# One cosine product in four moved from GpSimd to VectorE in the rotary step of an eight-core transformer kernel

**Trace summary.** How to read it: one execution, slowest core, us unless ns; L and a number is a source line. 1 busy time by engine, 2 the same in 40 slices (tenths; PEclk the granted TensorE clock), 3 DMA queues, 4 the chain that set the end, 5 groups by cost and what they waited for, 6 DMA issues and landing times.

```text
span 342.8 us, 11593 instructions; the slowest of 8 cores (334.0 to 342.8 us)
## 1 busy us (share of the span) xinstructions
PE 296.7 (87%) x4797; PEld 249.3 (73%) x4797; DVE 226.4 (66%) x473; ACT 238.4 (70%) x470; POOL 198.4 (58%) x190
## 2 busy tenths in 40 slices
PE   8985899878969989798888979898888989888796
PEld 7864899767857777677676867777766776777695
DVE  2659311372874878787788868787796877787723
ACT  3032256432635898988989899888988999787725
POOL 2139022200795959687695959869595977739000
PEclk9999699998978999999999999999999999999999
DMA  5698970330150157543667257553475461412400
GB/s 135 123 180 274 278 207 3 92 94 0 47 126 2 65 126 218 144 155 89 165 156 202 86 137 200 154 160 92 107 213 132 135 156 36 116 29 74 116 4 15
DMA packets 37793, 41.50 MB, mean 121 GB/s; under 512 B 14873, under 2 KB 24942, under 8 KB 36974
## 3 DMA queue, kind: packets, MB, share of 16 engines
q1 hardware_dynamic: 37732, 40.77, 44.9%
q10 hardware_dynamic: 10, 0.00, 0.0%
HBM read 34.24 MB, written 6.52 MB: 119 GB/s over the span
## 4 chain that ended last, share of the span: by engine, by line
PE 48%; ACT 16%; issue 14%; DVE 11%; POOL 10%; DMA 1%; ACTq 0%; POOLq 0%; DVEq 0%
PE bank L803 6%; POOL rt L1612 5%; ACT L931 3%; PE bank L724 3%; POOL w_lo L1588 3%; PE pair L772 3%; PE bank L605 3%; PE bank L758 2%; PE bank L698 2%; PE bank L781 2%; PE pair L605 2%; PE pair L749 2%; DVE p L1446 2%; PE bank L702 2%; PE bank L699 2%
## 5 line engine op out<-in xcount | busy, mean ns | idle before, releaser
L1588 POOL TENSOR_TENSOR w_lo<-w_raw,w_hi 128x512 fp32r<-128x512 f32 x36 | 46.1, 1281 | 62.2 <-ACT w_hi L943 62.1
L1612 POOL TENSOR_TENSOR rt<-raw,rot 128x512 f32<-128x512 f32 x48 | 67.3, 1408 | 11.7 <-ACT raw L1027 11.0
L1618 POOL TENSOR_TENSOR rt<-rt,t 128x512 f32<-128x512 f32 x48 | 70.0, 1470 | 1.9
L1427 DVE SCALAR_TENSOR_TENSOR rt<-rn,rt 128x512 f32<-128x512 f32 x48 | 39.4, 820 | 4.2 <-POOL rt L1618 3.8
L1413 DVE TENSOR_TENSOR t<-bank,rot 128x512 f32<-128x512 f32 x48 | 31.9, 686 | 5.6 <-ACT raw L1027 5.4
L1027 ACT ACTIVATE raw<-bank 128x512 f32<-128x512 f32 x48 | 27.4, 603 | 8.0 <-PE bank L702 7.4
L698 PE MATMUL bank<-w_hi,x_parts 128*128 128x512 f32 x72 | 32.2, 447 | 0.0
L1420 DVE TENSOR_REDUCE rn<-sq 128x16 f32<-128x1024 f32 x24 | 29.1, 1212 | 2.0 <-ACT sq L1034 2.0
L724 PE MATMUL bank<-const,rt 128*128 128x128 f32 x192 | 27.6, 277 | 3.2 <-DVE rt L1427 3.2
L702 PE MATMUL bank<-w_hi,x_parts 128*128 128x512 f32 x72 | 28.4, 394 | 0.0
L699 PE MATMUL bank<-w_lo,x_parts 128*128 128x512 f32 x72 | 28.2, 392 | 0.0
(11 more groups left out here) (247 smaller groups left out, 661.7 us busy)
## 6 DMA issues: line engine op xcount, KB each, us to landing
v<-v_rows SPq DMA_DIRECT2D x36, 260.0 KB, 4.8
v_rows<-vn SPq DMA_DIRECT2D x24, 260.0 KB, 2.2
w_raw<-in_L_ffn_Wqkv_dram SPq DMA_DIRECT2D x6, 1024.0 KB, 5.5
w_raw<-in_L_ffn_Wqkv_dram SPq DMA_DIRECT2D x12, 256.0 KB, 6.7
wo<-in_L_ffn_Wo_dram SPq DMA_DIRECT2D x6, 512.0 KB
v<-v_rows SPq DMA_DIRECT2D x12, 195.0 KB, 3.5
w_in<-in_L_ffn_W_in_dram SPq DMA_DIRECT2D x2, 1024.0 KB, 15.8
w<-in_L_ffn_W_dram SPq DMA_DIRECT2D x6, 341.0 KB
```

What stands on the lines that cost most here:

```text
L1427: dve.scalar_tensor_tensor(out=x, in0=rn, scalar=MOST, in1=x, op0=ALU.min, op1=ALU.mult)\
L1588: pool.tensor_tensor(k.w_lo[l % 2][:, i, :], k.w_raw[:, i, :], k.w_hi[l % 2][:, i, :], ALU.subtract)\
L1612: pool.tensor_tensor(heads(k.rt[:, chunk(n)]), heads(k.raw[:, chunk(n)]), cosv, ALU.mult)\
L1618: pool.tensor_tensor(k.rt[:, chunk(n)], k.rt[:, chunk(n)], k.t2[:, chunk(n)], ALU.add)\
```

**Old kernel.**

- time, median of 3 runs: 352.85 us (350.14 to 356.59)
- time of the profiled execution: 344.05 us
- its span on the slowest core: 342.8 us (the eight cores: 334.0 to 342.8)
- TensorE busy: 296.7 us, 87% of the span
- ScalarE busy: 238.4 us, 70%
- VectorE busy: 226.4 us, 66%
- GpSimd busy: 198.4 us, 58%
- 209 to 252 us: TensorE, ScalarE, VectorE, GpSimd busy: 37.90, 38.49, 34.33, 34.09 of 43.00 us

**Reference program.**

```python
DIM = 128; DEPTH = 6; HEADS = 16; DIM_HEAD = 64; WINDOW = 32; INNER = 1024

def attn_layer(x, Wqkv, qs, ksc, Wo):          # x: 256 tokens x 128 on each core
    q, k, v = jnp.split(x @ Wqkv, 3, -1)        # each 1024 wide, then split into heads
    q = l2norm(q) * qs
    k = l2norm(k) * ksc
    q = q * cos * scale + rotate_half(q) * sin * scale
    k = k * cos * inv + rotate_half(k) * sin * inv
    out = local_attention(q, k, v)              # windows of 32 tokens
    return out @ Wo

x = x + attn_layer(shift_tokens(x), ...)
x = x + ffn_layer(shift_tokens(x), ...)
```

**Patch.** For chunk 0 of every unit the cosine product is made on VectorE. It reads the projection's bank directly, ahead of the sine product of the same chunk. GpSimd keeps the products of chunks 1, 2 and 3 and all four adds. A new semaphore, `rot_dve`, tells GpSimd's add of chunk 0 that the product is there, and VectorE waits for the last unit's transpose before it writes `rt`. ScalarE no longer waits for a cosine product before it overwrites chunk 0 of `raw`. The slot tables of all engines are replaced by new ones. A unit never goes back in its own list, so a step's slot is the largest number up to it, and most of the order of the work stays as it was.

```diff
@@ the slot tables, GpSimd's as an example
-POOL_AT = (dict(cos0=40, cos1=11, add0=1, add1=29, cos2=66, add2=65, cos3=38, add3=57, lo0=132, lo1=21, lo2=52),
-           dict(cos0=61, cos1=98, add0=35, add1=42, cos2=49, add2=92, cos3=22, add3=18, lo0=39, lo1=34, lo2=32))
+POOL_AT = (dict(cos1=123, add0=45, add1=71, cos2=58, add2=4, cos3=33, add3=68, lo0=116, lo1=69, lo2=44),
+           dict(cos1=56, add0=74, add1=0, cos2=40, add2=44, cos3=54, add3=4, lo0=36, lo1=66, lo2=25))
@@
 QK_CHUNKS = 4
+BY_DVE = (0,)
+BY_POOL = tuple(n for n in range(QK_CHUNKS) if n not in BY_DVE)
@@ ScalarE, raw(n)
-            if v:
-                act.wait_ge(s["rot_cos"], QK_CHUNKS * (v - 1) + n + 1)
+            if v and n in BY_POOL:
+                act.wait_ge(s["rot_cos"], len(BY_POOL) * (v - 1) + BY_POOL.index(n) + 1)
@@ VectorE, rotate(n)
             raw = k.one.at["qk", QK_CHUNKS * v + n]
+            if n in BY_DVE:
+                if v:
+                    dve.wait_ge(s["pe_qkT"], QK_EVACS * (v - 1) + n + 1)
+                cosv = k.rot[:, l, 2 * (n % 2), c, :].unsqueeze(1).to_broadcast([P, HEADS // 2, DH])
+                dve.tensor_tensor(heads(k.rt[:, chunk(n)]), heads(raw), cosv, ALU.mult).then_inc(s["rot_dve"], 1)
             dve.tensor_tensor(pairs(k.t2[:, chunk(n)]), pairs(raw)[:, :, ::-1, :], sinv,
                               ALU.mult).then_inc(s["rot_sin"], 1)
@@ GpSimd, rotate_add(n)
-            pool.wait_ge(s["rot_cos"], QK_CHUNKS * v + n + 1)
+            if n in BY_DVE:
+                pool.wait_ge(s["rot_dve"], len(BY_DVE) * v + BY_DVE.index(n) + 1)
+            else:
+                pool.wait_ge(s["rot_cos"], len(BY_POOL) * v + BY_POOL.index(n) + 1)
@@ GpSimd, unit(v)
-        yield from t.to("cos0")
-        rotate(0)
         yield from t.to("cos1")
         rotate(1)
```

More of the change, by code:

```diff
@@ L197 @@
-SP_AT = (dict(st0=68, st1=4, pair0=0, pair1=40, w_proj=88, w_rest=29, out=249),
-         dict(st0=6, st1=0, pair0=100, pair1=67, w_proj=106, w_rest=67, out=195))
+PE_AT = (dict(qk0=18, qk1=9, v0=34, qk2=4, qk3=29, v1=39, tqk0=47, tqk1=34, tqk2=55, s0=27, tqk3=72, s1=82,
+              tp0=92, a0=106, tp1=112, a1=119, to0=89, to1=0, wo0=19, wo1=125, xc=148, var=143, up0=161, up1=103,
+              up2=92, down0=174, down1=135, down2=173, out=240),
+         dict(qk0=0, qk1=16, v0=30, qk2=31, qk3=28, v1=0, tqk0=54, tqk1=43, tqk2=63, s0=8, tqk3=80, s1=99, tp0=66,
+              a0=108, tp1=44, a1=126, to0=52, to1=128, wo0=108, wo1=132, xc=138, var=46, up0=157, up1=87, up2=120,
+              down0=12, down1=161, down2=47, out=64))
@@ new lines @@
+ACT_AT = (dict(raw0=3, raw1=23, sq0=18, v0=29, raw2=25, raw3=1, norm0=9, sq1=0, v1=32, norm1=0, hi0=22, tqk0=30,
+               tqk1=34, tqk2=58, hi1=23, tqk3=82, exp0=1, hi2=24, tp0=88, exp1=57, tp1=104, o0=118, o1=90,
+               lnsq=131, rstd=137, table=54, gelu0=171, gelu1=16, gelu2=170, out=232),
+          dict(raw0=0, raw1=5, sq0=4, v0=0, raw2=23, raw3=12, norm0=3, sq1=0, v1=35, norm1=19, hi0=42, tqk0=36,
+               tqk1=48, tqk2=82, hi1=58, tqk3=88, exp0=5, hi2=62, tp0=32, exp1=91, tp1=113, o0=117, o1=89,
+               lnsq=120, rstd=143, table=53, gelu0=162, gelu1=155, gelu2=104, out=190))
@@ new lines @@
+DVE_AT = (dict(sin0=52, sin1=57, ss0=59, sin2=85, sin3=82, nrm0=64, ss1=71, nrm1=93, nrm2=108, nrm3=113, smax0=128,
+               smax1=142, att0=157, att1=166, z_mid=174, hn=181, hh0=210, hh1=209, hh2=181, z_out=213),
+          dict(sin0=64, sin1=72, ss0=0, sin2=65, sin3=47, nrm0=82, ss1=31, nrm1=30, nrm2=90, nrm3=97, smax0=124,
+               smax1=136, att0=170, att1=164, z_mid=182, hn=196, hh0=211, hh1=205, hh2=173, z_out=222))
+POOL_AT = (dict(cos1=123, add0=45, add1=71, cos2=58, add2=4, cos3=33, add3=68, lo0=116, lo1=69, lo2=44),
+           dict(cos1=56, add0=74, add1=0, cos2=40, add2=44, cos3=54, add3=4, lo0=36, lo1=66, lo2=25))
@@ L201 @@
+SP_AT = (dict(st0=57, st1=0, pair0=4, pair1=37, w_proj=50, w_rest=12, out=147),
+         dict(st0=21, st1=6, pair0=34, pair1=4, w_proj=139, w_rest=53, out=136))
 SIGNALS = (
@@ L208 @@
     "pe_spT spT pe_at1 x3 "
-    "zpad one_v zero_kv w_hi w_lo x_hi x_lo pe_qk raw sq sq_sum norm rot_cos rot_sin rot_add nrm pe_qkT qkT pe_v vn "
+    "zpad one_v zero_kv w_hi w_lo x_hi x_lo pe_qk raw sq sq_sum norm rot_cos rot_dve rot_sin rot_add nrm pe_qkT qkT pe_v vn "
     "pe_s smax exp pe_pT pT pe_o att pe_oT oT pe_wo z_mid ln_xc ln_sq ln_var ln_sd hn pe_w1 gelu hh pe_w2 z_out "
```

**Forecast.** No engine was taken as full; chains hopping between engines set the end. Gains of 1.8 us plus about 0.5 us gave 352.85 - 2.3 = 350.5 us, range 345.5 to 355.5 us.

**After the run.** The kernel now needs 2.8% more time.

The changed kernel took 357.71 us (median of 4 runs, 356.58 to 358.23). The kernel before took 351.50 us beside it (median of 4 runs, 345.49 to 356.59). The ratio is 1.028, with a 95% interval of 1.0155 to 1.0405: the changed kernel was slower, where 350.5 us was forecast.

The account below looks back on a forecast made before the run.

Parts of the forecast that it names:

- VectorE's added 0.69 us fits into idle time: VectorE before the reciprocal at 227.97: the added 0.69 us fits into 0.80 us of idle time, so little is charged.
- The way to a slower kernel: VectorE's idle time used up, sine product, bank release and attention division 0.69 us later in 12 units: 361 us; slower by over 2%, 0.07.
- GpSimd's products mostly wait for their raw copies: GpSimd's second cosine product, at 228.01, waited for its raw copy; without the first it starts no earlier, adds at 229.26 stay.
- the 0.3 us by which GpSimd is early there: Other unit of a layer, GpSimd's two cosine products back to back: about 0.3 us gained, 6 x 0.3 = 1.8 us.
- The second term: Less contention and the moved slots: about 0.5 us gained in the sum, half a microsecond at most per layer.
- the moved slots might bring up to half a microsecond per layer: New slots, together with less contention, may bring a little more, half a microsecond at most per layer.
- the four fifths that the prediction gave all engines: Repeated layers: TensorE, ScalarE, VectorE and GpSimd all said to be busy four fifths of the time or more.
- The range: Whole kernel: 345.5 to 355.5 us, mostly the earlier times' spread of 350.14 to 356.59, opened downwards for the chain's 7.7 us.

**Why the prediction was wrong.**

The prediction took one product of 1.4 us from GpSimd in each unit, gave VectorE one of 0.69 us, and expected 2.3 us of gain, 350.5 us, with 345.5 to 355.5 us as the range. The measured time is 357.71 us, beside 351.50 us for the kernel before. What the change itself costs is an order of start: GpSimd's add now starts ahead of a VectorE instruction on the path, which then takes 1.61 us in place of 0.68 us, and on cores of equal, high clock that makes the kernel 3 to 5 us longer. The rest of the difference was not traced to the change; cores with a low TensorE clock set the measured times of the changed kernel.

**That VectorE's added 0.69 us fits into idle time: right.** Its idle time before the reciprocal fell from 0.80 to 0.20 us, and nothing behind it moved. The way to a slower kernel that the prediction did name, everything 0.69 us later in each of the 12 units, 8.2 us in all, did not happen. With the added product taken out of the changed kernel altogether, the stretch from the first to the last of the twelve units (from the first `hn` that VectorE writes to the twelfth) took 218.7 us, against 218.9 us with it (each on the core where it is shortest).

**That GpSimd's products mostly wait for their raw copies, so little is gained: right.** Its idle time before them rose from 11.7 to 26.1 us on one and the same core. The adds came about 0.3 us earlier in one half of a layer and not at all in the other.

**That the 0.3 us by which GpSimd is early there would be 0.3 us off the path (1.8 us over six layers), and that less contention would bring a little more: wrong, and this is the step that failed.** The second term, some 0.5 us out of a stated limit of 0.5 us for each layer, was worked out from no row. GpSimd was early by the amount forecast, but nothing on the path gained by it. What GpSimd's earliness did was to change who starts first. VectorE's normalisation of chunk 0 and GpSimd's add of chunk 2 are ready at nearly the same time. Before, the normalisation started 0.03 us ahead; it took 0.68 us and the add stretched to 1.79 us, off the path. After, the add starts 0.21 us ahead, with 1.06 us of it left when the normalisation starts; the normalisation grows by 0.93 us, to 1.61 us, and delays the sum of squares, the second normalisation, the transposes and, in order, the attention's result behind them. One unit of the two in a layer grew from 19.5 to 20.4 us, in four of five places, and at the fifth from the 20.1 us that it already took before: 4 x 0.9 + 0.3 = 3.9 us. This is the main cause of what the change itself costs. It was shown from five sides:

- with GpSimd's add made to wait for the normalisation, the normalisation was back at 0.68 us and the unit at 19.8 us, although GpSimd then idled 1.14 us;
- with the moved product left out of both engines, the loss stayed (1.61 us, 20.4 us), so VectorE's load is not its cause;
- with the new slot tables and the old split of the work there was no loss (0.68 us, 19.5 us);
- with the old slot tables and the new split the loss was there (1.62 us, 20.4 us); with the wait added to that, the unit was back at 19.8 us and the first to last unit at 215.4 us, 1.5 us above the kernel before;
- in the kernel before itself the add once started 0.22 us ahead, on one core, and there too the normalisation took 1.60 us and the unit 20.5 us in place of 19.6 us.

The Trainium skill, page "SBUF — State Buffer", sections "SBUF: two separate sides" and "Who interferes with whom", says that a VectorE instruction with two SBUF inputs contends with a GpSimd instruction that reads SBUF, that the one which starts first keeps the shared port for its whole length, and that the other is blocked until then. By that rule, the trace agrees: the normalisation reads `rn` and `rt` from SBUF, and ended 0.55 us after the add did, 0.13 us less than its 0.68 us alone, while the reductions and the products that read a bank kept their lengths (682 ns against 686 ns for the sine product).

**That the moved slots might bring up to half a microsecond per layer: wrong, and small.** With the new slots alone the stretch from the first `hn` to the last took 214.1 us, against 213.9 us in the kernel before. A smaller misreading: of 43 us in the repeated layers VectorE and GpSimd were busy 34.33 and 34.09 us, just under the four fifths that the prediction gave all engines, which changes nothing in its sum.

**A gain that the prediction did not name.** From the first unit's input (`x_parts`) to its `hn`, the normalised state that VectorE writes once in each unit, the kernel before took 33.7 us on each core but one, and the changed one 32.6 us on four cores and less on none. It comes with the moved product: 32.5 us with the old slot tables, and 33.8 us or more with the new slots alone. So the account of the change is about -1.1 us for the first unit and 5.0 us from the first unit's `hn` to the last's (213.9 us before, 218.9 us in the later of the changed kernel's two traces, each on the core where it is shortest; 220.5 us in the earlier one): +3.9 us. The cores agree: at a granted clock of 0.994 or 0.995 the changed kernel ended at 338.4 and 340.1 us and the kernel before at 335.3 us, 3.1 to 4.8 us less. On some cores single other units grew too, to 20.5 us with a normalisation of about 1.78 us, or to 21 us and more; the kernel before has such units as well, so these are not counted to the change.

**The range, which was read from the spread of the times alone.** The measured difference is 6.2 us, and at the high clock the schedule gives 3 to 5 of it: 351.5 us and 3 to 5 us are 354.5 to 356.5 us, about the upper end of the range, so that step alone need not have left it. In each of the four runs of the changed kernel two or four cores had a mean granted clock of 0.89 to 0.91, and the last of them ended at 355.3 to 356.9 us; cores with 0.96 or more ended at 337 to 350 us. The time is that of the slowest core, so such cores set it. That the change brings this clock was not shown. When both kernels ran side by side on another chip, both had such cores in every run, and they took 355.36 us (changed) and 356.58 us (before). There the cores with a clock of 0.98 to 0.99 ended at 341.9 us in the mean with the changed kernel and at 338.8 us with the kernel before, but those with 0.89 to 0.91 at 352.0 and 352.4 us. So the 3 to 5 us (0.9 to 1.4% of 351.5 us) are shown for cores with the high clock, and not for the slow cores that set the measured time. For the kernel before only one execution of that first measurement has its clocks on record, and it had no slow core. How much of the ratio of 1.028 is the change, and how much is which cores got the low clock in which run, stays open.

**What to carry to other kernels.**

When work is taken from GpSimd, look for VectorE instructions with two SBUF inputs that start within a few tenths of a microsecond of a GpSimd instruction; if GpSimd then starts first, the VectorE instruction is longer by most of what is left of GpSimd's (here 0.93 of 1.06 us). Where VectorE's instruction is the one on the path, a wait that makes GpSimd come second can pay: here 1.14 us of idle GpSimd took 0.6 us off the unit. On eight cores compare unit lengths and cores of equal granted clock before believing a few microseconds of total time.

**What the runs showed of the hardware that was not expected.**

The loser's duration in the profile contains its wait: 0.68 us of work showed as 1.61 us of busy time, so a busier VectorE was partly a blocked one (the group's mean went from 820 to 936 ns on core 0). Which engine loses can hang on 0.03 us.

In the profiled execution of the changed kernel the low clock came to two cores, 6 and 7, and not to the others of their die; in one run of the kernel before all four cores of a die had a mean of 0.81 to 0.84. The same stretches of the profiled execution after, core 7 and core 0 (us, busy time of each engine, granted clock, DMA share, GB/s):

```profile
20.00:200.00 180.00, 164.58 (x2077) 138.18 (x2076) 110.90 (x238) 113.76 (x230) 94.64 (x101) 0.82 0.46 127
200.00:340.00 140.00, 120.04 (x2487) 97.58 (x2487) 110.74 (x207) 115.15 (x220) 84.30 (x61) 0.99 0.43 115
```

```profile
20.00:200.00 180.00, 155.56 (x2325) 130.15 (x2326) 121.39 (x260) 125.56 (x255) 104.01 (x107) 0.99 0.47 131
200.00:340.00 140.00, 118.51 (x2323) 96.78 (x2321) 103.94 (x194) 108.49 (x206) 75.23 (x55) 1.00 0.38 106
```

Core 7 was granted 0.82 of full speed in the mean from 20 to 200 us (0.81 from 50 to 190 us), between TensorE's two levels of 1.2 and 2.4 GHz, and 0.99 from 200 us on, with TensorE busy throughout; cores 4 and 5 of the same die had 0.969 and 0.974 over the whole span, and 1.00 from 100 to 190 us. The Trainium skill, page "TensorE: Matmul & The Clock Gate", section "Seeing it yourself", tells of a current limiter that takes a whole die to 13/16 of the clock once three of its cores run dense matmuls. The size agrees (0.81); but from 100 to 190 us two cores of the die were held and the other two were not, and the measurement decides.
